# Layer 1's source scores of a two-layer graph attention kernel: spread by TensorE, or turned to eight rows and broadcast through DRAM

### What does this kernel compute?

```python
h = relu(layernorm(x))                       # x: 32 graphs x 256 nodes x 256 features
# layer 0, one head
Wh = h @ W
e = leaky((Wh @ a1)[:, :, None] + (Wh @ a2)[:, None, :])        # slope 0.2
attention = softmax(where(adj > 0, e, -9e15), axis=1)
x = x + leaky(attention @ Wh)
h = relu(layernorm(x))
# layer 1: gat_layer with 4 heads of 128, ELU, then gat_layer with 1 head of 256
def gat_layer(x, mask, W, a_src, a_dst, bias):                  # mask = (adj > 0) | eye
    xl = (x @ W).reshape(B, N, H, F)
    asrc, adst = einsum('bnhf,hf->bnh', xl, a_src), einsum('bnhf,hf->bnh', xl, a_dst)
    e = leaky_relu(asrc[:, :, None, :] + adst[:, None, :, :], 0.2)
    attn = softmax(where(mask[..., None], e, -1e9), axis=1)
    return einsum('bsdh,bshf->bdhf', attn, xl) + bias
x = x + gat_layer(elu(gat_layer(h, mask, W1, ...)), mask, W2, ...)
```

### Which lines change?

The source columns of all heads of a graph, 128 x 8, are turned by one TensorE product to 8 x 128, copied to SBUF by DVE, stored to DRAM, and read back from there, broadcast to 128 partitions, into `src1` in SBUF; `prelu_1` reads `src1` and not PSUM. SyncE issues both transfers after its loads. Vectors and layer 0's two weights are issued from ScalarE's queue, and the order of the remaining loads changes. DVE takes six of the 16 copies of `p1T`, it had three. The orders of all engines' lists and the banks are new throughout; `keep_busy(1, 2)` adds two filler products.

```diff
-TURNS_BY_VECTOR = {(0, 1), (0, 2), (1, 2)}
+TURNS_BY_VECTOR = {(0, 0), (0, 2), (1, 1), (1, 2), (1, 3), (3, 1)}
...
+        def rows_out(eng, g, b):
+            if g >= 2:
+                eng.wait_ge(columns_out[g - 2], 16)
+            eng.wait_ge(rows1_ps, count(g))
+            copy(eng, rows1[g % 2][:], bank[b][0:H * T, 0:P]).then_inc(rows1_ready, 1)
...
+            def spread_1(g):
+                sp.wait_ge(rows1_ready, count(g))
+                sp.dma_start(columns[g], rows1[g % 2][:]).then_inc(columns_out[g], 16)
                 sp.wait_ge(columns_out[g], 16)
                 if g >= 2:
                     sp.wait_ge(y1_ready, count(g - 2, H * T))
+                sp.dma_start(src1[g % 2][:].rearrange("q h n -> q (h n)"), columns[g].rearrange("r p -> (r p)").unsqueeze(0)
                              .broadcast_to([P, H * T * P])).then_inc(src1_in[g], 16)
...
+            load_vec(act)
+            load_wT(act, 0)
+            load_w(act, 0)
...
-            def spread_1(g, k, b, *before):
+            def turn_columns(g, b, *before):
                 pe.wait_ge(cols1_ready, count(g, T))
                 free(before)
-                for i in range(2):
-                    last = spread(bank[b][:, i * NN:(i + 1) * NN], lambda t: cols1[g][:, 0, 2 * k + i, t:t + 1])
-                last.then_inc(bc1_ps, 1)
+                turn(bank[b][0:H * T, 0:P], cols1[g][:, 0].rearrange("p h t -> p (h t)")).then_inc(rows1_ps, 1)
```

TensorE's list at the start, before and after (`...` leaves steps out):

```diff
             keep_busy(7, 10)
-            turn_h(0, 0, 0)
-            fold(0, 0, 1)
-            fold(0, 1, 1)
...
-            spread_0(0, 7)
-            fold(1, 0, 0, (hT_ready[0][0], 1))
-            fold(1, 1, 0)
-            spread_0(1, 1, (wa_ready, 1))
-            turn_h(0, 2, 3, (hT_ready[0][1], 1))
-            turn_h(0, 3, 7, (y0_ready, 2))
-            fold(2, 0, 0, (wa_ready, 2))
-            fold(2, 1, 0)
-            hp(0, 1, (y0_ready, 4))
-            fold(2, 2, 0)
-            fold(2, 3, 0)
...
+            fold(1, 0, 6)
+            wh_tile(1, 0, 7)
+            wh_tile(1, 1, 0, (wa_ready, 1))
+            fold(1, 1, 6)
+            hp(0, 1, (hT_ready[0][0], 1))
+            spread_0(1, 4, (hT_ready[0][1], 1))
+            turn_h(0, 2, 5, (y0_ready, 2))
+            turn_h(0, 3, 2, (cols0_ready, 2), (wh_ready[0], 1))
+            keep_busy(1, 2, (pos_ready, 1))
...
+            turn_columns(0, 0, (cols0_ready, 4), (wh_ready[1], 2))
+            hp(1, 2, (y0_ready, 6))
+            spread_0(3, 6, (cols1_ready, 2), (xl1a_ready[0], 1))
+            xl1b(0, 0, (rows1_ready, 1))
+            hp(2, 3, (cols0_ready, 6), (wh_ready[2], 1))
+            fold(2, 0, 4, (cols1_ready, 2), (xl1a_ready[0], 2))
+            turn_h(1, 1, 1, (cols0_ready, 6), (wh_ready[2], 2))
+            fold(2, 1, 4)
+            fold(2, 2, 4)
+            fold(2, 3, 4)
+            xl1a(1, 0, 2, (pos_ready, 2))
+            xl1a(1, 1, 6, (y0_ready, 8))
+            xl1b(1, 0, (xl1b_ready[0], 1), (xl1b_ready[0], 2))
+            turn_columns(1, 3, (pos_ready, 3))
+            turn_1(0, 0, 5, (cols0_ready, 8), (wh_ready[3], 1))
```

ScalarE's first `prelu_1` steps, after:

```diff
+            prelu_1(0, 0)
+            prelu_1(0, 1)
+            prelu_1(0, 2)
             exp_1(0, 0)
+            prelu_1(0, 3)
```

More of the change, by code:

```diff
@@ L305, in _ @@
             load_adj(sp, 1)
-            load_wT(sp, 2)
[L307 to L314, removed]
+            load_b2(sp)
+            load_x(sp, 2)
+            load_adj(sp, 3)
+            load_w(sp, 2)
+            load_w(sp, 1)
+            load_wT(sp, 2)
+            def spread_1(g):
+                sp.wait_ge(rows1_ready, count(g))
+                sp.dma_start(columns[g], rows1[g % 2][:]).then_inc(columns_out[g], 16)
                 sp.wait_ge(columns_out[g], 16)
@@ L317, in spread_by_dram @@
                     sp.wait_ge(y1_ready, count(g - 2, H * T))
-                sp.dma_start(src1[g % 2][:].rearrange("q h n -> q (h n)"), columns[g].rearrange("h t p -> (h t p)").unsqueeze(0)
+                sp.dma_start(src1[g % 2][:].rearrange("q h n -> q (h n)"), columns[g].rearrange("r p -> (r p)").unsqueeze(0)
                              .broadcast_to([P, H * T * P])).then_inc(src1_in[g], 16)
-            for g in sorted(BY_DRAM):
-                spread_by_dram(g)
+            for g in range(G):
+                spread_1(g)
             for g in range(G):
@@ L390, in hp_out, with prelu_1 @@
                                alpha=SLOPE).then_inc(pos_ready, 1)
-            def prelu_1(g, hd, b=None):
+            def prelu_1(g, hd):
                 before = ago(g, hd, Y1_SLOTS)
@@ L395, in prelu_1 @@
                     act.wait_ge(p1T_ps, count(before[0], H, before[1] + 1))
[L396 to L402, removed]
+                act.wait_ge(src1_in[g], 16)
+                act.wait_ge(cols1_ready, count(g, T))
                 for t in range(T):
-                    act.activation(y1[slot(g, hd, Y1_SLOTS)][:, t, :], src, ACT.Prelu, bias=cols1[g][:, 1, hd, t:t + 1],
-                                   alpha=SLOPE).then_inc(y1_ready, 1)
+                    act.activation(y1[slot(g, hd, Y1_SLOTS)][:, t, :], src1[g % 2][:, hd, :], ACT.Prelu,
+                                   bias=cols1[g][:, 1, hd, t:t + 1], alpha=SLOPE).then_inc(y1_ready, 1)
             def exp_1(g, hd):
@@ L443, in _ @@
-            hT_out(act, 0, 3, 7)
-            hT_out(act, 0, 2, 3)
+            wh_out(act, 0, 0, 2)
+            wh_out(act, 0, 1, 3)
+            hp_out(0, 1)
+            prelu_0(1, 0, 4)
+            prelu_0(1, 1, 4)
+            hT_out(act, 0, 2, 5)
+            hT_out(act, 0, 3, 2)
             exp_0(1, 0)
-            hp_out(0, 1)
             exp_0(1, 1)
-            prelu_0(2, 0, 1)
-            hT_out(act, 1, 0, 0)
-            prelu_0(2, 1, 1)
+            wh_out(act, 1, 0, 7)
+            wh_out(act, 1, 1, 0)
@@ L451, in _ @@
+            prelu_0(2, 0, 2)
+            prelu_0(2, 1, 2)
             exp_0(2, 0)
             exp_0(2, 1)
[L453 to L459, removed]
+            wh_out(act, 2, 0, 3)
+            wh_out(act, 2, 1, 1)
+            hp_out(1, 2)
+            prelu_0(3, 0, 6)
+            prelu_0(3, 1, 6)
             exp_0(3, 0)
+            xl1b_out(act, 0, 0, 0)
@@ L461, in _ @@
+            xl1b_out(act, 0, 1, 0)
             exp_0(3, 1)
[L462 to L469, removed]
+            hp_out(2, 3)
+            wh_out(act, 3, 0, 5)
+            hT_out(act, 1, 1, 1)
+            prelu_1(0, 0)
+            prelu_1(0, 1)
+            prelu_1(0, 2)
             exp_1(0, 0)
-            hT_out(act, 1, 2, 7)
+            prelu_1(0, 3)
@@ L472, in _ @@
+            xl1a_out(act, 1, 0, 2)
+            wh_out(act, 3, 1, 7)
+            xl1a_out(act, 1, 1, 6)
             exp_1(0, 1)
[L473 to L476, removed]
             exp_1(0, 2)
             exp_1(0, 3)
[L479 to L483, removed]
-            exp_1(1, 0)
@@ L485, in _ @@
[L485 to L491, removed]
-            exp_1(1, 1)
[L493 to L497, removed]
+            hT_out(act, 1, 2, 4)
+            hp_out(3, 1)
+            p1T_out(act, 0, 1, 7)
@@ L498, in _ @@
+            xl1b_out(act, 1, 0, 0)
+            xl1b_out(act, 1, 1, 0)
+            elu_exp(0, 0, 2)
+            prelu_1(1, 0)
+            prelu_1(1, 1)
+            p1T_out(act, 0, 3, 4)
+            xl1b_out(act, 2, 0, 1)
+            xl1b_out(act, 2, 1, 1)
+            prelu_1(1, 2)
+            prelu_1(1, 3)
+            elu_exp(0, 1, 0)
+            elu_exp(0, 2, 6)
+            elu_exp(0, 3, 5)
+            exp_1(1, 0)
+            exp_1(1, 1)
             exp_1(1, 2)
-            prelu_1(2, 1, 1)
@@ L500, in _ @@
-            p1T_out(act, 1, 1, 0)
             exp_1(1, 3)
-            xl2_out(act, 0, 0, 4)
-            xl2_out(act, 0, 1, 7)
[L504 to L509, removed]
+            prelu_1(2, 0)
+            xl1b_out(act, 3, 0, 2)
+            xl1b_out(act, 3, 1, 2)
+            prelu_1(2, 1)
+            exp_1(2, 0)
+            xl2_out(act, 0, 0, 3)
+            xl2_out(act, 0, 1, 7)
@@ L510, in _ @@
+            p1T_out(act, 1, 0, 4)
+            prelu_1(2, 2)
+            prelu_2(0, 0, 2)
+            prelu_1(2, 3)
+            p1T_out(act, 2, 0, 3)
+            elu_exp(1, 0, 7)
+            elu_exp(1, 1, 4)
+            prelu_2(0, 1, 2)
             exp_1(2, 1)
-            p1T_out(act, 1, 3, 7)
-            p1T_out(act, 2, 0, 5)
+            exp_2(0, 0, 1)
+            elu_exp(1, 2, 6)
+            elu_exp(1, 3, 5)
             exp_1(2, 2)
-            prelu_1(2, 3, 0)
-            exp_2(0, 0, 7)
@@ L516, in _ @@
[L516 to L525, removed]
-            exp_1(2, 3)
+            exp_1(2, 3)
+            p1T_out(act, 2, 1, 7)
+            prelu_1(3, 0)
+            elu_exp(2, 0, 2)
+            prelu_1(3, 1)
+            p1T_out(act, 2, 2, 1)
@@ L527, in _ @@
             exp_1(3, 0)
+            elu_exp(2, 1, 7)
+            p1T_out(act, 2, 3, 6)
+            elu_exp(2, 2, 5)
+            prelu_1(3, 2)
             exp_1(3, 1)
```

(264 more changed lines are left out.)

228 lines of the change are left out of this document (47 added, 181 removed).

### Where does the old version spend its time?

One profiled execution on the slowest core, in us unless ns is written; L12 is line 12 of the kernel. 1 busy time (PEld: TensorE's weight loads), 2 busy tenths in 40 slices (PEclk: granted clock), 3 DMA queues, 4 the chain that ended last, 5 costly groups with the idle time before them and its releaser, 6 DMA issues. The chain is left out here.

```text
span 104.5 us, 1885 instructions; the slowest of 8 cores (100.3 to 104.5 us)
## 1 busy us (share of the span) xinstructions
PE 98.3 (94%) x500; PEld 80.8 (77%) x500; DVE 75.5 (72%) x297; ACT 68.6 (66%) x198; POOL 20.5 (20%) x36
## 2 busy tenths in 40 slices
PE   6979998999999999999999999999999999999970
PEld 2277697888888888868888887988988888886650
DVE  0437786428246999999999998999998856507851
ACT  4022059140078889999899999999999976506410
POOL 4044369122602565303040000000000000000000
PEclk9999997555899999999999999999999999999999
DMA  1999999920000000000000000000101000000222
GB/s 43 179 236 230 373 274 127 328 80 0 0 0 0 0 3 0 0 6 0 3 0 0 0 0 0 0 6 0 53 3 50 0 0 6 0 0 0 100 100 100
DMA packets 4249, 6.02 MB, mean 58 GB/s; under 512 B 528, under 2 KB 2704, under 8 KB 4240
## 3 DMA queue, kind: packets, MB, share of 16 engines
q1 hardware_dynamic: 4240, 5.91, 20.7%
HBM read 4.86 MB, written 1.05 MB: 57 GB/s over the span
## 5 line engine op out<-in xcount | busy, mean ns | idle before, releaser
L900 PE MATMUL bank<-w_sb,hT 128*128 128x258 f32 (+2 forms) x96 | 25.3, 408 | 0.2 <-DMA w_sb<-w 0.2
L900 PEld LDWEIGHTS bank<-w_sb,hT 128*128 128x128 f32 x96 | 18.6, 204 | 3.7 <-DMA w_sb<-w 0.7
L961 PE MATMUL bank<-p1T,xl 128*128 128x256 f32 x64 | 16.1, 382 | 0.2 <-issue 0.2
L411 ACT ACTIVATE y<-y,shift 128x256 f32<-128x256 f32 x32 | 16.0, 521 | 0.1
L972 PE MATMUL bank<-w_sb,h2T 128*128 128x258 f32 x64 | 14.9, 381 | 0.0
L622 DVE CUSTOM_DVE_ANT_0 y<-y,far 128x256 f32<-128x256 f32 x32 | 14.0, 484 | 0.0
L972 PEld LDWEIGHTS bank<-w_sb,h2T 128*128 128x128 f32 x64 | 11.8, 190 | 1.6
L961 PEld LDWEIGHTS bank<-p1T,xl 128*128 128x128 f32 x64 | 11.5, 190 | 1.9 <-issue 0.7
L404 ACT ACTIVATE y<-bank,cols 128x256 f32<-128x256 f32 x32 | 12.7, 485 | 0.0
L858 PE MATMUL bank<-ident,y 128*128 128x128 f32 x80 | 11.9, 277 | 0.5 <-DVE y L633 0.4
L858 PEld LDWEIGHTS bank<-ident,y 128*128 128x128 f32 x80 | 9.3, 141 | 3.1 <-DVE y L633 1.2
(11 more groups left out here) (62 smaller groups left out, 142.5 us busy)
## 6 DMA issues: line engine op xcount, KB each, us to landing
adj_sb<-adj SPq DMA_DIRECT2D x4, 256.0 KB, 8.6
w_sb<-w SPq DMA_DIRECT2D x2, 512.0 KB, 11.6
out<-x_sb SPq DMA_DIRECT2D x8, 128.0 KB, 1.7
x_sb<-x SPq DMA_DIRECT2D x3, 256.0 KB, 5.7
w1T_raw<-w1T SPq DMA_DIRECT2D x1, 512.0 KB, 7.9
w2T_raw<-w2T SPq DMA_DIRECT2D x1, 512.0 KB, 9.6
x_sb<-x SPq DMA_DIRECT2D x2, 128.0 KB, 2.7
w0T_raw<-w0T SPq DMA_DIRECT2D x1, 256.0 KB, 4.0
```

The lines of the kernel that those rows point to most:

```text
L411: act.activation(y[:, t, :], y[:, t, :], ACT.Exp, bias=shift1[g][:, hd, t:t + 1], scale=-1.0, accum_out=den1[g][:, hd, t:t + 1]).then_inc( ...
L900: last = pe.matmul(dst, hT[n][g % 2][:, c, t * P:(t + 1) * P], w[n][:, c, columns], start=(c == 0), stop=(c == KC - 1))
L961: last = pe.matmul(bank[b][:, 0:NN], xl1[g % XL1_SLOTS][:, st, hd, :], pT[:, st * NN:(st + 1) * NN], start=(st == 0), stop=(st == T - 1))
```

### How long did it take before?

| | before |
|---|---|
| time of three runs, us | 106.41 (105.25 to 107.12) |
| profiled execution: time / span of its slowest core, us | 106.5 / 104.5 |
| busy in that span: PE, PEld, DVE, ACT, POOL, us | 98.3, 80.8, 75.5, 68.6, 20.5 |
| idle time before L377 (`prelu_0`) on ACT, us | 9.0 |
| idle time before L582 (`stats_of`) on DVE, us | 5.7 |
| 128 KB store of `out`, issue to landing, median, us | 1.7 |
| turns of broadcast source columns (layers 0 and 1) on PE | 40 |

### What was predicted before the run?

The prediction took TensorE to bound the kernel, with DVE and ACT nearly level. From 106.4 us it took 2.3 (TensorE's net saving) and 1.5 (clock and earlier start), added 0.5 (DVE): 103.1 us, range 99.5 to 107.0.

### What happened to the run time?

The edit saved 3.8% of the run time.

The kernel after takes 102.88 us (median of four executions, 101.55 to 103.87), the kernel before 106.7 us beside it (105.25 to 107.12): ratio 0.9615, 95% interval 0.9545 to 0.9685. Faster, by 3.8 us. Its profiled execution took 102.22 us, the span of its slowest core 100.5 us.

A forecast was written before the change was run, and what follows sets the result against it.

The forecast's parts named there:

- 28 turns less on TensorE: On TensorE, 32 turned broadcast blocks (3.5 us) give way to four turns (0.4 us), at about 0.11 us each.
- The fillers: On TensorE, two more filler products, at most 0.6 us each, nearer 0.4; net saving with the turns about 2.3 us.
- The way through DRAM: Between turn_columns(0) and turn_1(0, 0): store and broadcast, about 5 us per graph, hidden behind some 12 us of other products.
- The clock term: At 15 to 30 us on the slowest core: less clock loss, plus an earlier first product, 1.5 us together.
- earlier first product: At the start: weights on ScalarE's queue let the first product start perhaps 0.5 us sooner, within the 1.5 us.
- The 0.5 us given back: On DVE: three more p1T evictions and rows_out take back about 0.5 us.

### Why was the prediction right, and where it wasn't?

The forecast was 103.1 us (99.5 to 107.0), with 60% for faster; it came out at 102.88 us.

**The main cause: 28 turns less on TensorE. Right, and somewhat less than counted.** The change replaces 32 turns of broadcast source columns on TensorE by four turns of eight columns each. The prediction counted 0.11 us for a turn and 3.1 us for the 28. With the 28 turns put back into the new kernel, in front of the one product that replaced them, it took 106.05 us against 103.2 us: 2.9 of the 3.3 us by which the medians over all executions of the kernels before and after differ (106.5 and 103.2). Added elsewhere, in the turns of `y` behind the softmax (`turn_1`), they cost 1.1 us. The stretch from the first `cols_1` (DVE's copy of graph 0's score columns of layer 1, at about 26 us) to the end has a granted clock of 1.00 and hardly differs between the cores of a kernel. In it the turns cost 2.2 and 1.9 us. TensorE's busy time there rose by 2.6 and 2.4 us, not by 3.1, and its gaps took in up to 0.4 us. So some 2 us of the 3.1 us come back on a core.

**The fillers were miscounted.** The prediction subtracted two more filler products (products whose result nobody reads), 0.4 us each, and came to 2.3 us net. The new list has three more: `keep_busy(0, 2)` at the start has also become `keep_busy(0, 3)`. By the prediction's own prices the net saving would be 1.9 us. No run took the fillers out.

**The rest of the change is about 0.5 us, made of opposite parts.** Take the cores with a mean granted clock of 0.975 or more: they take 100.9 us before (median), 99.5 us after, and 101.7 us in the new kernel with the 28 turns put back. So on such a core the turns cost 2.2 us, and the rest of the change (order, fillers, loads) costs another 0.8 us over the kernel before. But more than half of the cores before (103 of 200) were under 0.975, and with the turns put back 16 of 80. The slowest core of eight gains from that.

**The way through DRAM is hidden. Right, but only by the new order.** It was forecast at 5 us, hidden behind 12 us of other products but for a small stall. It took 6.1 us from the turn to the landed rows on core 0, and ScalarE waited for them on two of eight cores only, once for 0.7 us. Put alone into the old order, the same way gave 126.0 us. The estimate was short because the broadcast of 512 KB took 3.8 us, where 3.3 were counted, and turn, copy and store took 2.3 us, where 1.7 were counted for the store alone.

**The clock term. Its size fits, its mechanism is not shown.** The prediction took 1.5 us for two things together: a shorter stretch at the half clock (1.2 of 2.4 GHz) on the slowest core, and an earlier first product. Over 25 executions of the kernel before, 44 of 200 cores were granted 0.958 or less; over ten of the kernel after, 5 of 80, four of them in one execution. The slowest core lay 2.9 us over the median core before (104.5 against 101.6 us, by spans) and 1.8 us after (101.4 against 99.6). That is 1.1 us of the 3.3; the other 2 us and a little are on the median core. This is another cut of the same 3.3 us than the 2.9 us of the turns, and doesn't add to it: with the turns put back, as few cores fell low (3 of 80) and the time was still 106.05 us, with a median core of 102.0 us against 101.6 before. Why the long falls became rare isn't settled. The prediction's reason was that folds (products of two columns) stood back to back. With the folds of layer 1's second matrix moved away in the old kernel, four of eight cores still fell between 16 and 24 us, one of them for 7 us as the same core did before, so those folds aren't needed for a fall; the run as a whole took 109.7 us because TensorE then waited 1.83 us for a copy and its clock fell a second time. With the old loads in the new kernel, long falls stood on the two cores on which TensorE had waited 1.8 and 1.9 us for layer 1's first transposed matrix (`w1T`). That points at waits for loads, and is not shown either.

**The earlier first product failed.** The prediction had it 0.5 us sooner, by the weights on ScalarE's queue. Layer 0's first product began at 7.7 to 9.4 us over the cores before and at 8.5 to 10.3 us after. The weights are issued sooner and land no sooner:

```profile
w_sb<-w ACTq DMA_DIRECT2D x1, 256.0 KB, 8.0
```

That row is of core 0 after: 8.0 us from issue to landing. Core 7 before:

```profile
w_sb<-w SPq DMA_DIRECT2D x1, 256.0 KB, 5.1
```

`w0` was issued at 3.1 us and landed at 7.6 to 9.3 us over the eight cores; now it is issued at 1.7 us and lands at 8.4 to 9.7 us. The Trainium skill, "DMA: Bandwidth & Descriptors", section "Issuing engines are not separate DMA queues", says that transfers started by different engines interleave on the same 16 DMA engines, and that issuing from several saves only the issuing time. The landing times agree. Yet the loads weren't worth nothing: with all of them back on one queue in the old order the new kernel took 104.8 us, 1.6 us more, though its first product began no later (8.1 to 10.3 us). So the step that failed is the earlier start; what the new loads bring lies elsewhere and stays open. This 1.6 us and the 2.9 us of the turns, each put back alone, are together more than the whole gain of 3.3 us, so they must not be added up.

**The 0.5 us given back didn't show.** It was counted for three more copies of `p1T` (the turned softmax) and the copies of the eight rows (`rows_out`) on DVE. DVE's busy time went from 75.5 to 75.2 us, while its masking took 443 ns each after and 484 ns before; no run moved these copies back. So 103.1 us lies close to 102.88 us partly by luck: the missed start and the turns and fillers counted too favourably made the forecast too low, the 0.5 us given back made it too high.

### What carries over to other kernels?

When an engine is busy 10 of 10 us, count the instructions of its list and price them by a row in which several stand back to back, and take that sum as an upper bound: here 1.9 to 2.2 us of the 3.1 us counted came back. The way of 6 us through DRAM was nearly free where the lists of all engines were laid out for it, and cost 20 us where they were not. On eight cores, look at the spread of spans and granted clocks as well as at the slowest core: a third of this gain lies in the spread.

### What did the runs show that was not expected?

A granted clock of 1.00 in the records doesn't mean that TensorE ran at full speed. The first eight projection products of layer 0 on core 1 after, then the first eight and the next eight on core 0 after:

```profile
9.09 2.77 PE L903 MATMUL bank<-w_sb,hT 128*128 128x258 f32 x8 [0.40 <-DMA w_sb<-w]
```

```profile
10.29 3.44 PE L903 MATMUL bank<-w_sb,hT 128*128 128x258 f32 x8
...
15.33 1.99 PE L903 MATMUL bank<-w_sb,hT 128*128 128x258 f32 x8
```

Core 1 was granted 0.50 for part of its row. Core 0 was granted 1.00 throughout, and took 3.44 us, 1.45 us more than for eight products of the same shape five us later. Ahead of it the engine had waited 1.14 us for `w0T` and had run ten fillers in 4.42 us, 0.44 us each. The Trainium skill, "TensorE: Matmul & The Clock Gate", section "Wait — 56ns, not 53.3ns?", gives 426.7 ns from start to start for products of 512 columns at 1.2 GHz and 215.7 ns at 2.4 GHz; by that, an estimate, the fillers of this trace ran at 1.2 GHz, under a record of 1.00. It also fits that cores with a record of 1.000 are not faster (98.7 to 100.5 us) than those with 0.983 (98.7 to 99.5 us).

From the first `cols_1` to the end, eight cores of the kernel after with spans from 97.9 to 101.9 us took 72.7 to 72.9 us, and the eight cores of the kernel before, with spans from 100.3 to 104.5 us, took 71.2 to 71.4 us. All that tells the cores of one kernel apart happens in the first 25 to 33 us. The two stretches can't be compared with each other, since other products stand in them.
